# Joining the two banks of each attention score pass into one max and one exponential instruction

**Trace summary.** The page is one execution under the profiler, slowest core; times in us unless marked ns, Lnnn a source line. Parts: engine busy times, 40 slices in busy tenths (PEclk is TensorE's granted clock), DMA queues, the critical chain, the costliest instruction groups (busy, mean ns, idle before and its releaser), DMA issues.

```text
span 273.2 us, 5793 instructions
## 1 busy us (share of the span) xinstructions
PE 251.8 (92%) x1968; PEld 180.6 (66%) x1968; DVE 177.8 (65%) x396; ACT 124.3 (46%) x244; POOL 108.5 (40%) x195
## 2 busy tenths in 40 slices
PE   0497999999999999999999999999999999999875
PEld 0164756766886688668866886678767876556533
DVE  1928588698767686768586858585858686630241
ACT  2404523727373637373737273827381736147100
POOL 2422140248038603860387038702880286039030
PEclk9999999989999999999999999999999999999997
DMA  6930000000000010001000100010001000100101
GB/s 218 296 123 0 2 1 0 7 0 2 2 5 2 1 41 5 2 0 38 5 0 0 38 5 0 0 38 5 0 0 38 5 0 0 42 5 2 38 0 38
DMA packets 6105, 6.88 MB, mean 25 GB/s; under 512 B 427, under 2 KB 5675, under 8 KB 6092
## 3 DMA queue, kind: packets, MB, share of 16 engines
q1 hardware_dynamic: 5804, 5.92, 6.8%
q10 hardware_dynamic: 288, 0.79, 0.8%
HBM read 4.34 MB, written 2.10 MB: 24 GB/s over the span
## 4 chain that ended last, share of the span: by engine, by line
PE 83%; DVE 9%; DMA 2%; POOL 2%; ACT 1%; issue 1%; POOLq 0%; SPq 0%
PE a_ps L807 16%; PE score_ps L875 15%; PE c_ps L941 11%; PE pv_ps L922 9%; PE score_ps L871 8%; PE scoret_ps L900 7%; PE a_ps L858 4%; PE score_ps L858 3%; PE c_ps L773 3%; DVE xn L547 2%; DMA xs<-in_L_attn_x 2%; PE c_ps L932 2%; PE a_ps L828 1%; PE score_ps L790 1%; PE a_ps L773 1%
## 5 line engine op out<-in xcount | busy, mean ns | idle before, releaser
L494 ACT ACTIVATE probs<-scoret_ps 128x512 f32<-128x512 f32 x96 | 52.5, 603 | 47.2 <-PE scoret_ps L900 47.1
L671 DVE TENSOR_REDUCE neg_max<-score_ps 128x2 f32<-128x512 f32 (+1 forms) x96 | 62.8, 685 | 15.1 <-PE score_ps L875 14.9
L395 POOL TENSOR_SCALAR_AFFINE_SELECT probs<-probs 128x256 f32<-128x256 f32 (+1 forms) x96 | 46.9, 509 | 21.8 <-ACT probs L494 20.9
L875 PE MATMUL score_ps<-k_t,q_t 48*128 48x128 f32 (+1 forms) x256 | 53.2, 308 | 0.0
L385 POOL TENSOR_SCALAR rstd<-mean_var 128x2 f32<-128x2 f32 x17 | 3.3, 192 | 113.7 <-DVE mean_var L556 113.7
L875 PEld LDWEIGHTS score_ps<-k_t,q_t 48*128 48x128 f32 x256 | 35.6, 186 | 16.6 <-issue 9.9
L900 PE MATMUL scoret_ps<-q_t,k_t 64*128 64x256 f32 (+1 forms) x256 | 37.0, 299 | 0.5 <-ACT probs L494 0.4
L871 PE MATMUL score_ps<-mask_bf,ident_bf 128*128 128x256 bf16 (+1 forms) x96 | 30.7, 320 | 0.7 <-DVE neg_max L671 0.3
L900 PEld LDWEIGHTS scoret_ps<-q_t,k_t 64*128 64x128 f32 x256 | 26.9, 186 | 5.0 <-issue 3.0
L922 PE MATMUL pv_ps<-probs,v 128*32 128x128 f32 (+1 forms) x512 | 25.8, 330 | 0.4 <-POOL probs L395 0.4
L485 ACT CAST q_t<-a_ps 128x512 fp32r<-128x512 f32 x16 | 9.3, 583 | 27.3 <-PE a_ps L858 27.3
(11 more groups left out here) (109 smaller groups left out, 476.3 us busy)
## 6 DMA issues: line engine op xcount, KB each, us to landing
xs<-in_L_attn_x SPq DMA_DIRECT2D x8, 256.0 KB, 7.4
out_y<-xs SPq DMA_DIRECT2D x8, 256.0 KB, 2.2
wqkv<-in_L_attn_w_qkv ACTq DMA_DIRECT2D x2, 384.0 KB, 4.8
qkv_bias<-in_L_attn_b_qkv SPq DMA_DIRECT2D x1, 384.0 KB, 6.8
wo<-in_L_attn_w_o SPq DMA_DIRECT2D x1, 256.0 KB, 6.9
wf<-in_L_ffn_weight SPq DMA_DIRECT2D x1, 256.0 KB, 7.6
q_t<-max_t SPq DMA_DIRECT2D x16, 16.0 KB
const<-in_consts SPq DMA_DIRECT2D x1, 176.0 KB, 4.6
```

Source lines behind the costliest of these rows:

```text
L395: nc.gpsimd.affine_select(out=blk, in_=blk, compare_op=ALU.is_ge, fill=0.0, base=0, pattern=[[0, blk.shape[1]], [1, P]], channel_multiplie ...
L494: nc.scalar.activation(probs[n // 6][:, n % 6, :], scoret_ps[n % 2][:], ACT.Exp).then_inc(exp_done, 1)
L671: nc.vector.tensor_reduce(neg_max[:, t, r, pairs.start:pairs.stop], score_ps[r][:].rearrange("p (h k) -> p h k", k=keys), AX.X, ALU.max, n ...
L875: last = mm(dst[:, i * keys:(i + 1) * keys], q_t[a.slot][rows, u, t * P:(t + 1) * P], k_t[a.slot][rows, u, 0:keys], start=False, stop=u == ...
```

**Timings so far.**

- time, median of 3: 275.13 us (271.88 to 275.77)
- the profiled execution's own time, and its span: 275.25 us, 273.2 us
- TensorE matmuls, busy: 251.8 us (92%), 1968 instructions
- VectorE busy: 177.8 us (65%), 396 instructions
- ScalarE busy: 124.3 us (46%), 244 instructions
- GpSimd busy: 108.5 us (40%), 195 instructions
- chain that ended last: PE 83%, DVE 9%, DMA 2%, POOL 2%, ACT 1%
- maxima (L671), 96 of 128x512: 62.8 us busy, mean 685 ns
- exponentials (L494), 96 of 128x512: 52.5 us busy, mean 603 ns
- causal masks (L395), 96: 46.9 us busy, mean 509 ns

**Computes.**

```python
x = x + attention(layernorm(x), w_qkv, b_qkv, w_o, b_o)      # x is (8, 256, 256)
x = x + ternary_linear(layernorm(x), weight, bias)

# attention: qkv = x @ w_qkv + b_qkv, rotary embedding on q and k, then
logits = einsum('bhqd,bhkd->bhqk', q, k) / sqrt(16)
logits = where(causal, logits, -9e15)
score = softmax(logits)
return einsum('bhqk,bhkd->bhqd', score, v).reshape(B, S, D) @ w_o + b_o

# ternary_linear: scale = mean(|weight|)
w_t = clip(round(weight / (scale + 1e-10)), -1, 1) * scale
return x @ w_t.T + bias
```

**Patch.** The two banks of each kind of score become one PSUM tensor of 2 x 512 columns. One maximum and one exponential instruction read both banks, and each signals once. The semaphores `max_done` and `exp_done` therefore count passes, and the waits on them are placed once ahead of a pass: for both of its fills in `scores` and `scores_t`, and in `causal`, which still masks the two halves by an instruction each. `FILLS` is 12.

```diff
-        score_ps = [bank(f"score_ps{i}") for i in range(2)]
-        scoret_ps = [bank(f"scoret_ps{i}") for i in range(2)]
+        def bank_pair(name):
+            return ctx.enter_context(nc.psum_tensor(name, [P, 2, 512], F32))
+
+        score_pair, scoret_pair = bank_pair("score_ps"), bank_pair("scoret_ps")
+        score_ps = [score_pair[:, i, :] for i in range(2)]
+        scoret_ps = [scoret_pair[:, i, :] for i in range(2)]
...
             def causal(b, m):
+                wait_apart(pool, exp_done, b.count(FILLS // 2, m + 1), pool_passed)
                 for n in (2 * m, 2 * m + 1):
-                    wait_apart(pool, exp_done, b.count(FILLS, n + 1), pool_passed)
...
-                for n in (2 * m, 2 * m + 1):
-                    wait(act, scoret_done, b.count(FILLS, n + 1))
-                    nc.scalar.activation(probs[n // 6][:, n % 6, :], scoret_ps[n % 2][:], ACT.Exp).then_inc(exp_done, 1)
+                wait(act, scoret_done, b.count(FILLS, 2 * m + 2))
+                nc.scalar.activation(probs[m // 3][:, 2 * (m % 3):2 * (m % 3) + 2, :], scoret_pair[:],
+                                     ACT.Exp).then_inc(exp_done, 1)
...
             def maxima(a, m):
-                for n in (2 * m, 2 * m + 1):
-                    r, t, pairs, keys = score_fill(n)
-                    wait(dve, score_done, a.count(FILLS, n + 1))
-                    nc.vector.tensor_reduce(neg_max[:, t, r, pairs.start:pairs.stop],
-                                            score_ps[r][:].rearrange("p (h k) -> p h k", k=keys),
-                                            AX.X, ALU.max, negate=True).then_inc(max_done, 1)
+                _, t, pairs, keys = score_fill(2 * m)
+                wait(dve, score_done, a.count(FILLS, 2 * m + 2))
+                nc.vector.tensor_reduce(neg_max[:, t, :, pairs.start:pairs.stop],
+                                        score_pair[:].rearrange("p r (h k) -> p r h k", k=keys),
+                                        AX.X, ALU.max, negate=True).then_inc(max_done, 1)
...
             def scores(a, m):
+                wait(pe, max_done, a.count(FILLS // 2, m))
                 for n in (2 * m, 2 * m + 1):
                     r, t, pairs, keys = score_fill(n)
-                    wait(pe, max_done, a.count(FILLS, n - 1))
...
             def scores_t(b, m):
+                wait(pe, exp_done, b.count(FILLS // 2, m))
                 for n in (2 * m, 2 * m + 1):
-                    wait(pe, exp_done, b.count(FILLS, n - 1))
```

More of the change, by code:

```diff
@@ L666, in maxima @@
             def maxima(a, m):
-                for n in (2 * m, 2 * m + 1):
-                    r, t, pairs, keys = score_fill(n)
-                    wait(dve, score_done, a.count(FILLS, n + 1))
-                    nc.vector.tensor_reduce(neg_max[:, t, r, pairs.start:pairs.stop],
-                                            score_ps[r][:].rearrange("p (h k) -> p h k", k=keys),
-                                            AX.X, ALU.max, negate=True).then_inc(max_done, 1)
+                _, t, pairs, keys = score_fill(2 * m)
[3 more added lines that the diff above has]
+                                        AX.X, ALU.max, negate=True).then_inc(max_done, 1)
             def split_maxima(b):
                 view, dst = neg_max[:], max_parts
-                wait(dve, max_done, b.count(FILLS, FILLS))
+                wait(dve, max_done, b.count(FILLS // 2, FILLS // 2))
                 wait(dve, maxt_ps, b.count(1, 0))
@@ L787, in busy_end @@
                 if n == 0:
-                    pe.wait_ge(max_done, FILLS * B)
+                    pe.wait_ge(max_done, FILLS // 2 * B)
                 for _ in range(4):
@@ L848, in qk_transpose @@
                 if n == 2 and a.c > 0:
-                    wait(pe, max_done, a.count(FILLS, 0))
+                    wait(pe, max_done, a.count(FILLS // 2, 0))
                 if n >= 4:
```

**Forecast.** The prediction took the tensor engine, busy for 92% of the span, to bound the kernel. About 1.15 us in each of seven turns, 8 us, less 1 us for overlapping waits, gave 275.1 + 7 = 282 us, between 276.5 and 287.

**Effect.** Slower: a run takes 3.0% more time than it did.

The change made the kernel slower: the ratio of the times is 1.0299, with a 95% interval of 1.0232 to 1.0365. The median of ten executions was 288.98 us, and 274.98 us for the kernel before. The ratio leaves out executions more than 1.5% above the fastest of their kernel, seven of ten for the changed kernel (287.68 to 293.87 us) and two of ten for the kernel before, so that it compares 282.6 us, the mean of the other three (282.52 to 282.65 us), with 274.4 us.

What follows compares the result with a forecast made beforehand.

Steps and rivals of the forecast that it cites:

- That the tensor engine's waits decide, and not the shorter instructions: Whole kernel: only what the tensor engine waits for matters; savings on maxima and exponentials fall on engines with spare time.
- The release of pass 1 comes 0.5 us late: Pass 1, until now released by the first maximum, waits for the joint one, ending near 138.2 us: 0.5 us lost.
- The start of pass 3 comes 0.25 us late: Pass 3's weight load at 145.62 us must wait for pass 2's joint maximum and release, about 145.85: 0.25 us.
- VectorE's queue behind pass 5: Joint maximum of pass 5 ends later, moving VectorE's queue up to 0.5 us; a transpose waits for v's copy: about 0.3 us.
- The exponential of pass 0: After pass 0, the joint exponential releases the next transposed pass about 0.1 us late; other passes have enough slack.
- The sum of a turn, 1.15 us: One 27.6 us turn: the losses at passes 1, 3, 5 and the exponential of pass 0 make about 1.15 us.
- Seven such turns and nothing else, 8 us less 1: Whole run: about 1.15 us in each of seven full turns, or 8 us, less 1 us for waits absorbing one another.
- the three terms that exist: The predicted delays in a turn at pass 1 (0.5 us), pass 3 (0.25 us) and behind pass 5 (about 0.3 us).

**Why the prediction was right in its total, and where its terms missed.**

The prediction was 282.0 us, between 276.5 and 287, and slower. The ratio of 1.0299 stands for 282.6 us against 274.4, 8.2 us more, where the prediction had 7; the median of all ten executions, 288.98 us, lies above the range. The main cause of the loss is the coarser waiting around the maxima. With 512-wide instructions kept, but the pair of maxima started only when both fills were done and the next pass held until both maxima were, a turn took 28.58 us against 27.58, and the kernel 1.0417 times the time of before. The change itself has these two waits and takes 28.36 us a turn, so the joint instructions only soften them. Point by point:

- **That the tensor engine's waits decide, and not the shorter instructions: right.** VectorE's and ScalarE's busy times fell by 3.2 and 1.3 us, and the kernel still got slower.
- **The release of pass 1 comes 0.5 us late: right.** Holding each pass until both maxima of the one before are done, and nothing else, cost 0.49 us a turn; in the changed kernel the pass starts 0.47 us later after its maximum began than before.
- **The start of pass 3 comes 0.25 us late: right, a little large.** Pass 2 to pass 3 took 2.67 us instead of 2.47, 0.20 us more.
- **VectorE's queue behind pass 5 makes the tensor engine wait 0.3 us more for the copy of v: right in kind, too large, and one step off.** Starting the maxima late, and nothing else, cost 0.23 us a turn. In the changed kernel the wait is one step earlier, where the transposes of the maxima wait 0.29 us for the attention output, and the wait of 0.25 us for v has gone; the stretch takes 0.18 us more.
- **The exponential of pass 0 releases the next transposed pass 0.1 us late: wrong.** The term had no row behind it. No weight load waited for an exponential ahead of the last sequence, and with the exponentials alone joined, a turn stayed at 27.58 us and the ratio was 1.0016 (0.9928 to 1.0105).
- **The sum of a turn, 1.15 us: too large.** It was 0.79 us. Read in the changed kernel, the three terms that exist come to 0.47 + 0.20 + 0.18 = 0.85 us, so they hardly absorb one another; the excess is the exponential's term and the three estimates, which were 0.20 us too large together.
- **Seven such turns and nothing else, 8 us less 1: this step failed.** The five turns of the middle account for 4.0 us. The rest is lost in the opening and at the end, which the sum never looked at: 11.5 us in the profiled execution of the changed kernel, and, as an estimate, 8.2 less 4.0, so 4.2 us in the executions behind the ratio. The total came out right partly by luck: a turn rated too dear stood in for an opening that was left out.

The opening deserves the look it did not get. There the pipeline holds one or two sequences, so less other work lies between two score passes: the tensor engine stood idle for a maximum for 0.32 us ahead of pass 3 of the first sequence before and for 0.85 us after, and for 1.32 us ahead of pass 5. In the profiled execution of the changed kernel, of 290.42 us, the granted clock was 0.57 between 40 and 52 us and 0.56 between 60 and 70 us, where the kernel before has 1.00 in both. The clock has two levels, 1.2 and 2.4 GHz, and these are stretches mostly at the lower. It fell behind the first of the two waits, which ended at 40.07 us, and was at 0.50 from 42 us on, so the second wait, which ended at 46.41 us, came when the clock was already low. With six filler matmuls added around those waits it was 1.00 from 40 to 70 us, and from the first sequence's first maximum to the third's it took 51.4 instead of 58.8 us, close to the 50.2 us of the kernel before. So in that profile most of the opening's loss goes with the clock. Starting the maxima late, and nothing else, points the same way: 3.8 of its 5.6 us lie in the opening, with a clock of 0.59 between 52 and 60 us, where the kernel before has 0.79.

How much of the measured 3% is clock stays open. The executions behind the ratio have no profile, and their mean clock, 0.968, does not settle it: another execution of the changed kernel took 287.68 us at 0.969, and executions of the kernel before in the later comparisons had 0.967 to 0.993 and took 271.84 to 277.4 us. The changed kernel with fillers had a ratio of 1.0252 (1.0123 to 1.0380), too close to 1.0299 to tell.

The Trainium skill's page "Perfetto Trace Analysis", section "Optimizing Scalar/DVE Operations", says of both sides of this change: grouping into larger operations can improve throughput "if the engine is saturated", and where Scalar or Vector are not saturated but cause bubbles on other engines, "breaking up instructions may allow work to be completed sooner". By that, the trace agrees: VectorE was busy for 65% and ScalarE for 46%, and the joint maximum made the bubbles grow, from 1.6 to 8.1 us of waits for a maximum between 82 and 250 us.

**What to carry to other kernels.**

Joining two instructions saves a fixed cost on their engine, here 0.06 us for a pair of maxima, and turns two events into one: the first result comes later by up to a whole instruction, and the start by up to a whole fill. Where the consumer is the bottleneck and reuses a buffer as soon as the first result is out, price those two delays at each use, against the time that the consumer would otherwise have started, and keep the instructions split where one of them bites. Price the thin opening and the end apart from the steady turns: they have less other work to hide a wait, and in the profile here the clock fell there as well.

**What the runs showed of the hardware.**

- One maximum over two PSUM banks, 128x1024, took 1.22 us against 1.28 us for two of 128x512 in a row; one exponential of 1024 columns took 1.03 us, and two of 512 columns 1.09 us. Reading across the bank boundary in one instruction cost nothing visible.
- In the profiled execution of the changed kernel TensorE was busy for 0.22 us between 39 and 40 us, in a wait of 0.85 us for a maximum; from 42 to 50 us its granted clock was 0.50, from 52 to 58 us 1.00, and from 60 to 68 us 0.50 again. With six more filler matmuls nearby it was 1.00 throughout, and from the first sequence's first maximum to the third's it took 51.4 instead of 58.8 us. One profile of each was read.
- The changed kernel's ten executions ran from 282.52 to 293.87 us, the ten of the kernel before from 271.88 to 277.2 us; four of the changed kernel with fillers, in a separate comparison, from 278.88 to 284.47 us. Why the changed kernel spreads so far is not shown.
